# Two adaLN blocks on eight cores: every engine's order and the PSUM banks laid out anew, dummy matmuls left out

## The chip, the cores and the metric

One Trainium2 chip, all 8 cores, one sequence of the batch on each core and no traffic between cores. The metric is the device time in microseconds of the slowest core for one execution.

## What is computed

Two transformer-like blocks on x (8 x 1024 x 128), each block a state space mixer and then a mixture of experts, both behind a layer norm with adaptive scale and shift. Cut to what matters:

```python
mod = (silu(L0_c) @ L0_wmod).reshape(8, 6, 1, 128)      # sa, ca, ga, sb, cb, gb
h = layernorm(x) * (1 + ca) + sa
# block 0, mixer: 256 inner channels, 16 states, causal convolution of 4 taps
xc, z = split(h @ W_in); xc = silu(conv(xc) + conv_b)
dt_raw, B, C = split(xc @ W_x, [1, 17])
dt = softplus(dt_raw @ W_dt + b_dt); A = -exp(A_log)
state = exp(dt * A) * state + dt * B * xc                # over 1024 steps
y = (sum over states of state * C + D * xc) * silu(z)
x = x + ga * (y @ W_out)
# block 0, experts: 8 experts, all computed, the two best of a softmax kept, plus a shared one
x = x + gb * moe(layernorm(x) * (1 + cb) + sb)
# block 1, mixer: 128 channels, 16 states, 3 taps, C applied after the sum over the states
# block 1, experts: 8 linear experts with bias, the two best of a softmax kept
```

## The kernel before

The sequence of a core is cut into chunks: four of 256 positions for block 0 (`E0`), and 128, 256, 256, 256, 128 for block 1 (`E1`). Channels and states are laid over the 128 partitions. A state group of a chunk is one index `p` (64 in block 0, 16 for each chunk) or `q` (40 in block 1, 8 for each chunk).

Block 0, for each p: `exp0(p, i)` on ScalarE makes the decay `da` (L983, two instructions), `product(p)` on VectorE makes `u` = dtx * B into PSUM (L1169), `scan0(p, i)` on VectorE runs the recurrence (L1184, two instructions), `hc(p)` on GpSimd multiplies with C (L851), and TensorE sums over the states (`sums0`, L1529). After two p, `carry0` on VectorE copies the last column of both states (L1192); the next chunk starts from it. Block 1, for each q: `exp1` on ScalarE (L997), `u1` on GpSimd (L872), `scan1` on VectorE (L1205), sums on TensorE (L1542), `carry1` (L1213).

Before its first p, a chunk needs a chain over all engines: layer norm (`stats`, `aggr`, `var_eps` on VectorE; `rstd`, `shift` on GpSimd, L820 and L825; `norm` and `hT` on ScalarE, L912 and L927), the convolution with the input projection on TensorE (`xs0`, L1462), a SiLU (L938), `xdbl0` (L1485, L951), `dtpre0` (L1494), a softplus on ScalarE (`abs0`, `softexp0`, `softln0`: L960, L965, L970), `dt0` on VectorE (L1151), `dtx0` on GpSimd (L836), and then stores of dt and dtx to DRAM and loads of them spread over the partitions (SyncE, L650 and L660). `gates` on VectorE (L1107 to L1114) and `fold_out0`, `fold_moe0`, `fold_blk1` on GpSimd (L794, L800, L806 to L812) work the adaptive gates into weights.

After a chunk's sums: `ygate0`, output projection, `residual0`, the second layer norm, router logits, `route` (18 small dependent VectorE instructions in block 0, L1344 to L1365; 17 in block 1, L1340 to L1362), `split` (4 more), experts (`h1`, `cb`, `second0` on TensorE, `silu_h` on ScalarE, `hw0` on VectorE), `residual_moe0`. Block 1 has `cy`, `gate1`, `residual1`, its own route, `combT1` and `bias1`, and `mix1` (L1312, 64 instructions), which adds the experts' outputs to x.

What sets the order: `tasks()` lists all tasks of each engine, and `plan()` (L337) sorts them by the numbers in `PLANNED` (L161). Each engine runs its own list in that order, and every task waits on semaphores for what it needs, so a task that waits holds up all that stands behind it on its engine. The buffers between the engines are rings: u has 2 places, h 4, da 6 in block 0; in block 1 da and u have 3 each. A ring's place must be free before it is written, so ScalarE can be at most 5 state groups ahead of the scans in block 0.

TensorE's results outside u and b_rep go through four PSUM banks. `BANKS` (L325) says for each use, in TensorE's order, which bank it takes; `claim` (L1390) waits until the last holder of that bank is done with it. `KEEP_WARM` (L330) gives for each such use a number of matmuls of the identity with itself that are run ahead of it into the claimed bank and never read (`keep_warm`, L1385):

```python
def keep_warm(b):
    for _ in range(next(claims)):
        pe.matmul(mm[:, b, 0:P], ident[:], ident[:], start=True, stop=True)
```

They are 84 in all. Twelve more (`warm_up`, L1402) stand at the start.

ScalarE has to load a function table (`ACT_TABLE_LOAD`) when its work goes from SiLU to the exponential and logarithm or back.

Of the kernel before, what the change touches and what calls it, by code (L numbers as in the profile page):

```python
# [92 lines left out]
def tasks():  # L93
# [57 lines left out]
    for f in range(2):  # L151
        for c in range(N1 if f else N0):
# [25 lines left out]
        "constants_rest": (71,),  # L178
        "w_conv0": (43,),
        "diag_d": (125,),  # L180
        "fold_out0": (155,),
        "fold_moe0": (161,),
        "w_conv1": (142,),
        "fold_blk1": (187,),
        "rstd": (33, 111, 117, 132, 604, 886, 1184, 1478, 993, 1295, 1498, 1727, 1547, 1845, 1924, 2137, 2191),
        "shift": (41, 124, 131, 140, 612, 893, 1192, 1485, 1012, 1303, 1511, 1745, 1553, 1852, 1931, 2145,
# [47 lines left out]
    "dve": {
        "mods_a": (63,),
        "mods_b": (149,),
        "neg_a": (82,),
        "gates": (128,),
# [1520 lines left out]
```

How the kernel before makes its waits and increments, by code:

```python
        def wait(engine, s, n):  # L527
            if n > 0:
                engine.wait_ge(s, n)
# [103 lines left out]
            def rows0(c):  # L634
                sp.wait_ge(s_xdbl0, c + 1)
                sp.dma_start(rows0_d[c], xdbl[1:1 + 2 * NS, c % 2, 0:E0[c]]).then_inc(s_rows0[c % 2], 16)
# [1 line left out]
            def c0(c):  # L639
                n = SHI * E0[c]
                src = rows0_d[c][NS:2 * NS, :].rearrange("(a i) t -> a (i t)", a=SLO)
                sp.wait_ge(s_rows0[c % 2], done(c))
                wait(sp, s_hc, PC0 * (c - 1))
                sp.dma_start(c_rep[:, c % 2, 0:n], src.unsqueeze(0).broadcast_to([R, SLO, n])).then_inc(s_c0[c % 2], 16)
# [2 lines left out]
                def f(c, m):  # L648
                    sp.wait_ge(s_ready, c + 1)
                    sp.dma_start(dst[c][m], src[:, m, 0:E0[c]]).then_inc(s_done[c % 2][m], 16)
# [3 lines left out]
                def f(c, m):  # L654
                    n = KPH * E0[c]
                    sp.wait_ge(s_stored[c % 2][m], done(c))
                    wait(sp, s_used, PC0 * (c - 1))
                    rows_in = src[c][m].rearrange("(r k) t -> r (k t)", k=KPH)
                    sp.dma_start(dst[:, c % 2, n * m:n * m + n], rows_in.unsqueeze(1).broadcast_to([R, SLO, n])
                                 ).then_inc(s_done[c % 2][m], 16)
# [2 lines left out]
            def free_steps1(c):  # L664
                wait(sp, s_da1, PH * (c - 1))
                wait(sp, s_u1, PH * (c - 1))
                if c % 2:
                    sp.wait_ge(s_da0, PC0 * (N0 - 1))
```

## Time and profile before

| | |
|---|---|
| median of 3 runs | 354.64 us (351.77 to 358.4) |
| the profiled execution | 351.0 us |
| its span on the slowest core (core 5) | 349.2 us |
| spans of the 8 cores | 341.2 to 349.2 us |
| busy: TensorE, VectorE, ScalarE, GpSimd | 257.8, 290.8, 192.2, 169.1 us |
| instructions | 4747 |

The span runs from the first to the last instruction of a core; 1.8 us of the execution lie outside it. Idle time is given in the rows with what ended it, and "L1184" is line 1184 of the kernel.

### The profile page before, as it was taken

Reading aid. Unit: us, or ns where it says so; the run is one execution under the profiler, and the core shown is the slowest. Engines: PE = TensorE matmul, PEld = TensorE weight load, DVE = VectorE, ACT = ScalarE, POOL = GpSimd, SP = SyncE. Lnnn points to the kernel's source line nnn. Section 1 sums busy time; section 2 is a strip of 40 time slices with the busy share of each in tenths; the row PEclk is TensorE's granted clock in tenths of the full one; section 3 lists DMA queues with packets and bytes.
Section 4 is the critical chain, followed back from the end, with each engine's and each line's share of the span. In section 5 each row is a group of like instructions: output and inputs, shape, how many; then the busy total and the mean of one; then the engine's idle time right before and its main releaser. Section 6 shows DMA issues by size and latency. Waiting matters only on the chain. (4 is left out here: it accounts for less than half of the span.)

```text
span 349.2 us, 4747 instructions; the slowest of 8 cores (341.2 to 349.2 us)
## 1 busy us (share of the span) xinstructions
PE 257.8 (74%) x1366; PEld 171.3 (49%) x1366; DVE 290.8 (83%) x722; ACT 192.2 (55%) x393; POOL 169.1 (48%) x197
## 2 busy tenths in 40 slices
PE   6699996769789677956786598869165691865984
PEld 6476684336455447633674465748043461322532
DVE  1330069999999999999999999778999669997796
ACT  4226396477666757578487358784456472431300
POOL 2866127555764553465474464255754236552100
PEclk9565889756895579986799889988759698556799
DMA  6942554401630192000210000614100062000000
GB/s 145 281 105 66 179 180 159 150 4 60 200 103 4 23 267 74 3 0 0 78 33 0 0 2 1 186 44 140 59 1 0 32 198 98 0 2 0 17 16 23
DMA packets 12748, 25.58 MB, mean 73 GB/s; under 512 B 1673, under 2 KB 7473, under 8 KB 12594
## 3 DMA queue, kind: packets, MB, share of 16 engines
q1 hardware_dynamic: 12722, 25.28, 24.7%
q8 instruction: 11, 0.18, 0.2%
q14 instruction: 15, 0.12, 0.1%
HBM read 21.41 MB, written 3.87 MB: 72 GB/s over the span
## 5 line engine op out<-in xcount | busy, mean ns | idle before, releaser
L851 POOL TENSOR_TENSOR sums<-h,c_rep 128x512 f32<-128x512 f32 x64 | 80.9, 1270 | 72.6 <-DVE h L1184 66.4
L983 ACT ACTIVATE da<-dt_rep,pack_mix 128x256 f32<-128x256 f32 x128 | 57.1, 499 | 37.4 <-DVE h L1184 37.3
L1184 DVE TENSOR_TENSOR_SCAN h<-da,carry,u 128x256 f32<-128x256 f32 x96 | 67.3, 727 | 0.0
L1205 DVE TENSOR_TENSOR_SCAN sums<-da,carry,u 128x256 f32<-128x256 f32 (+1 forms) x64 | 52.0, 857 | 2.0 <-issue 1.9
L1169 DVE TENSOR_TENSOR u<-dtx_rep,b_rep 128x512 f32<-128x512 f32 x64 | 43.0, 676 | 8.6 <-DMA dtx_rep<-dtx 8.6
L1388 PE MATMUL mm<-ident 128*128 128x128 f32 x168 | 31.8, 335 | 18.5 <-DVE ddx L1157 5.2
L1388 PEld LDWEIGHTS mm<-ident 128*128 128x128 f32 x168 | 26.8, 235 | 26.9 <-DVE ddx L1157 6.0
L872 POOL TENSOR_TENSOR u<-rep 128x256 f32<-128x256 f32 (+1 forms) x24 | 23.4, 975 | 18.9 <-DVE sums L1205 18.9
L872 POOL TENSOR_TENSOR u<-dtx_rep,dt_rep 128x512 f32<-128x512 f32 x16 | 22.2, 1397 | 17.9 <-DVE sums L1205 12.0
L820 POOL TENSOR_TENSOR rstd<-var_eps,neg_half 128x2 f32<-128x2 f32 (+1 forms) x17 | 12.4, 730 | 35.1 <-DVE neg_mean L1144 35.1
L1529 PE MATMUL mm<-sums,state_sum 128*32 128x256 f32 x256 | 22.0, 473 | 9.3 <-POOL sums L851 9.2
L997 ACT ACTIVATE da<-rep,pack_mix 128x128 f32<-128x128 f32 (+1 forms) x48 | 18.5, 428 | 16.7 <-DVE sums L1205 16.6
L1542 PE MATMUL mm<-sums,state_sum 128*32 128x256 f32 (+1 forms) x160 | 14.1, 470 | 16.2 <-DVE sums L1205 16.2
L1462 PE MATMUL mm<-hA,w_conv 128*128 128x256 f32 x64 | 22.9, 519 | 3.9 <-POOL w_conv L774 3.9
L1583 PE MATMUL mm<-hB,pack_moe 128*128 128x256 f32 x80 | 23.5, 425 | 0.5 <-ACT sg L1010 0.5
L1607 PE MATMUL mm<-pack_moe,hw 128*128 128x128 f32 x144 | 21.7, 298 | 2.3 <-DVE hw L1256 2.3
L890 ACT ACT_TABLE_LOAD x18 | 23.1, 1283 | 0.3
L1607 PEld LDWEIGHTS mm<-pack_moe,hw 128*128 128x128 f32 x144 | 20.0, 211 | 5.3 <-DVE hw L1256 3.7
L1679 PE MATMUL mm<-pack_blk,hB 128*128 128x512 f32 x32 | 21.3, 794 | 0.0
L1184 DVE TENSOR_TENSOR_SCAN h<-da,u 128x256 f32<-128x256 f32 x32 | 19.4, 661 | 2.1 <-ACT da L983 2.1
L1312 DVE SCALAR_TENSOR_TENSOR x<-mm,comb,x 128x128 f32<-128x128 f32 x64 | 20.1, 345 | 1.2 <-PE mm L1679 0.7
L912 ACT ACTIVATE xn<-x,shift,rstd 128x128 f32<-128x128 f32 x32 | 14.0, 485 | 12.1 <-POOL shift L825 11.9
(179 smaller groups left out, 503.7 us busy)
## 6 DMA issues: line engine op xcount, KB each, us to landing
dt_rep<-dt SPq DMA_DIRECT2D x8, 512.0 KB, 5.4
dtx_rep<-dtx SPq DMA_DIRECT2D x8, 512.0 KB, 5.8
...
```

The source lines that it names most:

```text
L851: pool.tensor_tensor(sums0[:, p % SP0, :, 0:n], h[:, p % HP, :, 0:n], v, ALU.mult).then_inc(s_hc, 1)
L872: pool.tensor_tensor(u1[:, q % UP, :, 0:n], b_rows, dtx_k.unsqueeze(1).to_broadcast([P, 2, n]), ALU.mult).then_inc(s_u1, 1)
L890: act.preload_act_table_set("natural_log_exp_and_others")
L983: ins = act.activation(da0[:, p % DP0, i, 0:n], dt_rep[:, c % 2, n * k:n * k + n], ACT.Exp, scale=a0[:, k, s:s + 1])
L1169: dve.tensor_tensor(u[:, p % UB, :, 0:n], dtx_rep[:, c % 2, n * k:n * k + n].unsqueeze(1).to_broadcast([P, 2, n]), b_rep[:, ip, :, 0:n], A ...
L1184: ins = dve.tensor_tensor_scan(h[:, p % HP, i, 0:n], da0[:, p % DP0, i, 0:n], u[:, p % UB, i, 0:n], carry0[:, ring, i:i + 1] if c else 0.0 ...
L1205: ins = dve.tensor_tensor_scan(sums1[:, q % SP1, i, 0:n], da1[:, q % DP1, i, 0:n], u1[:, q % UP, i, 0:n], carry1[:, ring, i:i + 1] if c el ...
L1388: pe.matmul(mm[:, b, 0:P], ident[:], ident[:], start=True, stop=True)
L1462: pe.matmul(v[:, CW * m:CW * m + n], w_conv0[:, k, P * m:P * m + P], hA[:, o:o + n], start=(k == 0), stop=False)
L1529: ins = pe.matmul(v[R * k:R * k + R, CW * m:CW * m + n], state_sum[:], sums0[:, (KPH * b + k) % SP0, i, 0:n], start=False, stop=(ip == IP ...
L1583: ins = pe.matmul(v[:, CW * k:CW * k + n], w1[:, 2 * j + k, :], hB[:, A0[c]:A0[c] + n], start=True, stop=True)
L1607: ins = pe.matmul(acc[:, D * i:D * i + D], src[:, P * i:P * i + P], w2[:, e, :], start=(e == 0 and i == 0), stop=(e == NE), skip_group_che ...
```

## The change

All numbers of `PLANNED`, for the five engines, are replaced. They were sparse numbers up to 2385 and are now places in the order (0, 1, 2, ...). Tasks, instructions, shapes and rings are the same; what changes is the order on each engine and which of the four banks a use takes. `KEEP_WARM` becomes empty, so the 84 dummy matmuls go; `warm_up` stays.

```diff
-        "dt_store0": (219, 248, 349, 381, 566, 585, 787, 824),
+        "dt_store0": (11, 12, 22, 23, 31, 32, 41, 42),
...
-        "dtx_load0": (261, 285, 393, 410, 604, 622, 830, 840),
+        "dtx_load0": (18, 19, 29, 30, 37, 38, 47, 48),
...
 BANKS = (
-    "01230123023012301230201203023220313013203203201202013203210232121312012020120203023012012302130210100313212310"
-    "231022321012101230312032110313023102120303120303"
+    "00010110220202213200320111010230320232323010013202323212233131022003013020331121123333220100001001312131100033"
+    "102022233313200010233301110200333313211110130200"
 )
...
-KEEP_WARM = (0, 0, 0, 0, 0, 0, 1, 0, 0, 0, 0, 0, 0, 0, 0, 1, 15, 0, 0, 0, 0, 2, 6, 0, 0, 0, 0, 0, 0, 0, 2, 1, 0,
...
-             0, 0, 0, 3, 0, 0, 0, 0, 0, 1, 0, 0, 0, 0, 0, 0, 2, 1, 0, 0, 0, 0, 4, 0, 0, 0)
+KEEP_WARM = ()
```

Line numbers of the changed kernel are 10 lower than those of before from the engines' code on.

**ScalarE at the start.** In the kernel before, from the softplus of chunk 0 to the last piece of that of chunk 1 (xs and zs are SiLUs, da the exponentials of the state groups, dt the softplus):

```order
L960 ACTIVATE dt<-mm 128x512
L890 ACT_TABLE_LOAD
L965 ACTIVATE dt<-dt 128x512
L970 ACTIVATE dt<-dt 128x512
L938 ACT_TABLE_LOAD
L938 ACTIVATE xs<-mm 128x512
L943 ACTIVATE zs<-mm 128x2x256
L927 ACTIVATE hA<-mm,mods 128x256
L943 ACTIVATE zs<-mm 128x2x256
L951 COPY xdbl<-mm 33x256
L890 ACT_TABLE_LOAD
L983 ACTIVATE da<-dt_rep,pack_mix 128x256 x4
```

The same engine in the changed kernel, from the end of the softplus of chunk 0 to the end of that of chunk 1:

```order
L960 ACTIVATE dt<-dt 128x512
L902 ACTIVATE xn<-x,shift,rstd 128x128 x4
L917 ACTIVATE hA<-mm,mods 128x256 x2
L973 ACTIVATE da<-dt_rep,pack_mix 128x256 x12
L902 ACTIVATE xn<-x,shift,rstd 128x128 x2
L928 ACT_TABLE_LOAD
L928 ACTIVATE xs<-mm 128x512
L880 ACT_TABLE_LOAD
L973 ACTIVATE da<-dt_rep,pack_mix 128x256
L941 COPY xdbl<-mm 33x256
L973 ACTIVATE da<-dt_rep,pack_mix 128x256 x9
L950 ACTIVATE dt<-mm 128x512
```

The SiLU of chunk 1 stood ahead of all exponentials of the state groups, and the softplus of chunk 1 among the first six of them; now 12 exponentials stand ahead of the SiLU and 22 ahead of the softplus, with two table loads between.

**VectorE in the steady part of chunk 0.** Before (u is a product, h a scan):

```order
L1184 SCALAR_TENSOR_TENSOR h<-da,u 128x256 x4
L1169 TENSOR_TENSOR u<-dtx_rep,b_rep 128x512
L1192 COPY carry<-h 128x4
L1169 TENSOR_TENSOR u<-dtx_rep,b_rep 128x512
L1184 SCALAR_TENSOR_TENSOR h<-da,u 128x256 x4
```

Now:

```order
L1174 SCALAR_TENSOR_TENSOR h<-da,u 128x256 x2
L1159 TENSOR_TENSOR u<-dtx_rep,b_rep 128x512
L1174 SCALAR_TENSOR_TENSOR h<-da,u 128x256 x2
L1182 COPY carry<-h 128x4
L1159 TENSOR_TENSOR u<-dtx_rep,b_rep 128x512
L1174 SCALAR_TENSOR_TENSOR h<-da,u 128x256 x2
```

Each carry copy now stands right behind the scan that it copies from, and each product right behind the scan that frees its place in the ring of two.

**VectorE at the first route of block 0.** Before, each small instruction stood between scans and products:

```order
L1344 TENSOR_REDUCE mx<-mm 128x2
L1184 SCALAR_TENSOR_TENSOR h<-da,carry,u 128x256
L1169 TENSOR_TENSOR u<-dtx_rep,b_rep 128x512
L1345 TENSOR_TENSOR lgs<-mm,mx 128x16
L1192 COPY carry<-h 128x4
L1169 TENSOR_TENSOR u<-dtx_rep,b_rep 128x512
L1349 SCALAR_TENSOR_TENSOR pick<-lgs,rev 128x16
```

Now the 18 of the route and the 4 of the split stand in one piece, of which these are the first:

```order
L1334 TENSOR_REDUCE mx<-mm 128x2
L1335 TENSOR_TENSOR lgs<-mm,mx 128x16
L1339 SCALAR_TENSOR_TENSOR pick<-lgs,rev 128x16
L1340 TENSOR_REDUCE mx<-pick 128x2
L1341 TENSOR_TENSOR pick<-pick,mx 128x16
L1342 SCALAR_TENSOR_TENSOR lgs<-pick,lgs 128x16
```

All nine routes stand so in the changed kernel.

## Rows read from the trace of the kernel before

**Rows 1.** Stages of core 5: busy time of each engine in each stretch.
```profile
core 5: us, PE busy (x) PEld busy (x) DVE busy (x) ACT busy (x) POOL busy (x), PEclk, DMA share, GB/s
0.00:44.34 44.34, 38.52 (x132) 27.21 (x133) 8.54 (x36) 16.55 (x29) 22.89 (x59) 0.73 0.56 153
44.34:206.71 162.37, 123.31 (x697) 83.13 (x695) 159.79 (x338) 108.04 (x215) 90.62 (x81) 0.79 0.24 72
206.71:282.00 75.29, 52.19 (x342) 37.85 (x342) 63.43 (x154) 46.91 (x96) 35.05 (x35) 0.82 0.20 59
282.00:323.10 41.10, 25.14 (x116) 13.36 (x116) 38.36 (x102) 16.90 (x45) 19.54 (x20) 0.68 0.16 53
323.10:349.20 26.10, 18.63 (x80) 9.70 (x80) 20.71 (x96) 3.81 (x10) 1.02 (x4) 0.89 0.06 19
```

**Rows 2.** Waits of VectorE: line, releaser, us in total, times, longest.
```profile
DVE dt L1151 <- ACT dt L970: 9.4, 1, 9.4
DVE u L1169 <- DMA dtx_rep<-dtx: 8.6, 1, 8.6
```

**Rows 3.** VectorE's timeline at the start: start, us, instruction, idle before.
```profile
35.07 0.69 DVE L1151 SCALAR_TENSOR_TENSOR dt<-mm,dt 128x512 f32<-128x512 f32 x1 [9.36 <-ACT dt L970]
...
44.34 1.29 DVE L1169 TENSOR_TENSOR u<-dtx_rep,b_rep 128x512 f32<-128x512 f32 x2 [8.57 <-DMA dtx_rep<-dtx]
47.70 2.42 DVE L1184 TENSOR_TENSOR_SCAN h<-da,u 128x256 f32<-128x256 f32 x4 [2.08 <-ACT da L983]
...
59.98 2.41 DVE L1184 TENSOR_TENSOR_SCAN h<-da,u 128x256 f32<-128x256 f32 x4
```

**Rows 4.** The other engines at the start: ScalarE, GpSimd, TensorE.
```profile
32.45 1.28 ACT L890 ACT_TABLE_LOAD   x1
33.75 0.63 ACT L965 ACTIVATE dt<-dt 128x512 f32<-128x512 f32 x1
...
46.69 1.70 ACT L983 ACTIVATE da<-dt_rep,pack_mix 128x256 f32<-128x256 f32 x4
...
25.65 2.62 POOL L800 TENSOR_TENSOR pack_moe<-pack_moe,gates 128x1152 f32<-128x1152 f32 x1
...
35.84 1.26 POOL L836 TENSOR_TENSOR dtx<-dt,xs 128x512 f32<-128x512 f32 x1 [3.58 <-DVE dt L1151]
...
33.73 3.78 PE L1462 MATMUL mm<-hA,w_conv 128*128 128x256 f32 x8
```

**Rows 5.** A carry copy in chunk 0, VectorE and GpSimd.
```profile
62.31 0.67 DVE L1169 TENSOR_TENSOR u<-dtx_rep,b_rep 128x512 f32<-128x512 f32 x1
62.89 0.94 DVE L1192 COPY carry<-h 128x4 f32<-128x4 f32 x1
...
61.31 2.50 POOL L851 TENSOR_TENSOR sums<-h,c_rep 128x512 f32<-128x512 f32 x2 [1.87 <-DVE h L1184]
```

**Rows 6.** VectorE's groups by form: the carry copies of block 0.
```profile
L1192 DVE COPY carry<-h 128x4 f32<-128x4 f32 x24 | 13.5, 563 | 0.0
```

**Rows 7.** A carry copy and a route instruction in block 1, beside GpSimd.
```profile
299.30 0.17 DVE L1213 COPY carry<-sums 128x4 f32<-128x4 f32 x1
299.38 1.30 DVE L1349 SCALAR_TENSOR_TENSOR pick<-lgs,rev 128x16 f32<-128x16 f32 x1
...
299.34 1.30 POOL L872 TENSOR_TENSOR u<-dtx_rep,dt_rep 128x512 f32<-128x512 f32 x1 [1.27 <-DVE sums L1205]
```

**Rows 8.** Route instructions: the first and last that took long, and two back to back.
```profile
115.21 0.86 DVE L1357 TENSOR_TENSOR pick<-pick,mx 128x16 f32<-128x16 f32 x1
...
302.08 1.32 DVE L1351 TENSOR_TENSOR pick<-pick,mx 128x16 f32<-128x16 f32 x1
...
221.15 0.17 DVE L1349 SCALAR_TENSOR_TENSOR pick<-lgs,rev 128x16 f32<-128x16 f32 x1
221.36 0.17 DVE L1350 TENSOR_REDUCE mx<-pick 128x2 f32<-128x16 f32 x1
```

**Rows 9.** Scans and GpSimd's products side by side in block 1.
```profile
233.82 6.36 DVE L1205 TENSOR_TENSOR_SCAN sums<-da,carry,u 128x256 f32<-128x256 f32 x6
...
237.98 1.65 POOL L872 TENSOR_TENSOR u<-dtx_rep,dt_rep 128x512 f32<-128x512 f32 x1 [0.62 <-DVE sums L1205]
```

More of the change, by code:

```diff
@@ L162 @@
     "sp": {
-        "load": (0, 4, 9, 14, 18, 22, 27, 32, 42, 47),
[10 rows of a table removed]
-        "store": (1987, 2174, 2286, 2349, 2385),
+        "load": (2, 0, 3, 1, 4, 9, 8, 6, 5, 7),
[10 rows of a table added]
+        "store": (69, 71, 72, 73, 74),
     },
@@ L177 @@
         "constants": (0,),
[L178 to L186, printed above, removed]
[10 rows of a table removed]
+        "constants_rest": (1,),
+        "w_conv0": (4,),
@@ L197 @@
+        "diag_d": (5,),
+        "fold_out0": (8,),
+        "fold_moe0": (9,),
+        "w_conv1": (6,),
+        "fold_blk1": (14,),
+        "rstd": (2, 10, 12, 15, 37, 58, 81, 105, 54, 78, 95, 117, 123, 131, 138, 150, 153),
+        "shift": (3, 11, 13, 16, 38, 59, 82, 106, 55, 79, 96, 118, 124, 132, 139, 151, 154),
[8 rows of a table added]
     },
     "act": {
-        "silu_c": (42,),
-        "neg_a": (65,),
-        "low_rank": (172,),
-        "norm": (44, 137, 144, 155, 617, 896, 1198, 1492, 1023, 1313, 1514, 1749, 1555, 1859, 1934, 2148, 2200),
[15 rows of a table removed]
@@ L218 @@
[L218 to L225 removed]
[7 rows of a table removed]
+        "silu_c": (0,),
+        "neg_a": (3,),
+        "low_rank": (6,),
@@ L233 @@
     },
     "dve": {
[L235 to L238, printed above, removed]
-        "stats": (21, 64, 68, 74, 583, 865, 1155, 1464, 973, 1272, 1485, 1705, 1537, 1818, 1911, 2123, 2181),
-        "aggr": (27, 72, 79, 81, 593, 875, 1165, 1470, 981, 1281, 1491, 1713, 1541, 1830, 1917, 2130, 2185),
-        "var_eps": (30, 78, 84, 85, 601, 883, 1170, 1474, 990, 1290, 1494, 1718, 1543, 1833, 1920, 2134, 2187),
-        "dt0": (211, 341, 558, 779),
-        "ygate0": (545, 825, 1122, 1438),
@@ L244 @@
-        "residual0": (575, 855, 1147, 1457),
-        "shared": (925, 1228, 1454, 1680),
-        "hws": (932, 1237, 1461, 1685),
-        "residual_moe0": (964, 1264, 1480, 1697),
-        "product": (296, 302, 322, 328, 353, 360, 379, 386, 406, 413, 432, 439, 458, 465, 484, 491, 510, 517,
[13 rows of a table removed]
-        "split": (811, 818, 831, 836, 1134, 1137, 1142, 1146, 1335, 1340, 1345, 1352, 1569, 1572, 1575, 1578),
[16 rows of a table removed]
-        "route": (672, 682, 690, 695, 700, 729, 734, 741, 746, 751, 762, 773, 777, 785, 792, 797, 801, 806, 968,
[9 rows of a table removed]
+        "mods_a": (3,),
@@ new lines @@
+        "mods_b": (6,),
+        "neg_a": (4,),
+        "gates": (7,),
+        "stats": (0, 8, 11, 14, 86, 180, 270, 361, 168, 263, 337, 420, 434, 481, 490, 567, 603),
+        "aggr": (1, 9, 12, 15, 87, 181, 271, 362, 169, 264, 338, 421, 435, 482, 491, 568, 604),
+        "var_eps": (2, 10, 13, 16, 88, 182, 272, 363, 170, 265, 339, 422, 436, 487, 492, 569, 605),
+        "dt0": (5, 40, 68, 140),
+        "ygate0": (81, 174, 266, 355),
+        "residual0": (85, 179, 269, 360),
+        "shared": (162, 259, 332, 417),
@@ L289 @@
+        "hws": (163, 260, 334, 418),
+        "residual_moe0": (167, 262, 336, 419),
+        "product": (17, 18, 21, 25, 28, 32, 35, 39, 43, 47, 50, 54, 57, 61, 64, 69, 72, 76, 79, 84, 91,
[13 rows of a table added]
+        "split": (114, 115, 116, 117, 215, 216, 217, 218, 297, 298, 299, 300, 390, 391, 392, 393),
[14 rows of a table added]
+        "route": (96, 97, 98, 99, 100, 101, 102, 103, 104, 105, 106, 107, 108, 109, 110, 111, 112, 113,
[8 rows of a table added]
     },
     "pe": {
-        "warm_up": (10,),
-        "mods_a": (60,),
-        "mods_b": (125,),
-        "gate_rows": (116,),
@@ L313 @@
[L313 to L321 removed]
+        "warm_up": (0,),
@@ new lines @@
+        "mods_a": (1,),
+        "mods_b": (11,),
+        "gate_rows": (12,),
+        "low_rank": (6,),
+        "xnT": (2, 13, 14, 22, 36, 68, 95, 127, 62, 93, 119, 148, 157, 168, 177, 188, 195),
+        "xs0": (4, 5, 15, 16, 17, 19, 28, 29),
+        "zs0": (3, 24, 31, 32),
+        "xdbl0": (7, 18, 25, 42),
+        "dtpre0": (8, 20, 26, 45),
+        "out0": (35, 63, 92, 125),
+        "combT0": (40, 75, 101, 131),
+        "spread_b": (9, 10, 23, 33, 44, 59, 72, 89),
[9 rows of a table added]
+        "cmat": (67, 115, 124, 165, 166),
```

50 lines of the change are left out of this document (15 added, 35 removed), and 163 rows, old and new, of tables (KEEP_WARM, PLANNED).

## Prediction

> **What bounds the kernel now.** I read the stages first [rows 1]. VectorE is busy 290.9 us of the 349.2. In the long stage from 44.34 to 206.71, block 0, it is busy 159.8 of 162.4 us, so there every microsecond added to its queue or taken from it counts. It is idle elsewhere: 35.8 us before the first product (44.34 less 8.54), 11.9 in 206.71 to 282.00, 2.7 in 282.00 to 323.10, 5.4 in the last 26.1 us. The last three are 20 us of block 1. Then the waits of VectorE [rows 2]: the two long ones are one chain at the start, 9.4 us for the softplus and 8.6 us for the load of dtx. The reader is to see that no other engine is a bound (ScalarE 192, GpSimd 169, TensorE 258 with the dummies in it), and that the others matter by what VectorE waits for and by what they do to its instructions. That second point is in the timelines. A carry copy of four columns, which has no work in it, lasts until GpSimd's multiplication is over: it starts at 62.89 and ends at 63.83, and GpSimd's pair ends at 61.31 + 2.50 = 63.81 [rows 5]. The 24 of block 0 take 563 ns each, 13.5 us in all [rows 6].
>
> **The change part by part.**
>
> *Spacing on VectorE.* An instruction that depends on nothing just issued starts before its predecessor ends: 62.89 against 62.31 + 0.67 = 62.98, 0.09 early [rows 5]. One that depends on its predecessor starts after the end: 221.36 against 221.32, 0.04 late [rows 8]. So putting an instruction behind the one that it waits for costs 0.13 us. By the order, 32 products of block 0 now stand so, none before: +4.2 us.
>
> *Carries.* All 24 of block 0 now stand behind the scan that they wait for, and that scan also releases GpSimd's multiplication. Who is first? GpSimd starts 0.08 after what releases it (35.84 against 35.07 + 0.69 [rows 3, 4]), VectorE 0.04 after. A copy that started 0.04 ahead of GpSimd ran in 0.17, and the instruction behind it, which started 0.04 after GpSimd, ran until GpSimd was done, 1.30 [rows 7]. So the copy should get through. It then costs 0.04 + 0.09 + about 0.06 = 0.19, where it now costs 0.56 less the overlap of 0.09, 0.47: 24 x 0.28 = 6.7, -6.7 us. Bounds: from -6.7 to +26 (a rival, below).
>
> *Routes.* 173 small instructions (9 routes and 4 splits). Where they stand between scans and meet nothing they cost what lies between two starts, about 0.07; back to back 0.21 [rows 8]. By the order 44 of them stand behind another one before and 164 now. 120 x 0.14 = +16.8 us if none were held up before. But 23 were, between the first at 115.21 and the last at 302.08 [rows 8], for 0.6 to 1.2 us each, 21 us in all by the distance between starts. Now GpSimd runs dry while VectorE routes, since it waits for scans: one hit for each piece in block 0, up to three in block 1, where its ring is three deep. Block 0, three routes within the stage: 66 x 0.21 + 3 x 0.7 = 16.0 against 12.9 now, +3. Block 1 (107 instructions, 26.8 us now): 22.5 plus 7 hits of 1.1 = 30.2, +3.4; the bounds are no hit, -4.3, and three in each of five pieces, +12.
>
> In block 1 a hit isn't all loss. When scans and GpSimd's products overlap, both slow down: six scans take 6.36 us, 1.06 each, and the product 1.65 instead of 1.30 [rows 7, 9], against about 0.6 for a scan in block 0 (2.42 for four [rows 3]). GpSimd's work costs VectorE time whatever stands beside it. I take +3 for both together.
>
> *Chains.* residual, stats, aggr and var_eps now follow each other at once, and shared and hws: 47 such neighbours against 5. 42 x 0.13 = +5.5, half of it in each block.
>
> *The start.* Now: dt at 35.07, dtx loaded at 44.34, first scan 47.70, and the scans of the seventh group at 59.98 [rows 3]. In the new order the gates' matmuls no longer stand between the convolution and dt; the constants stand ahead of the first rstd and zs ahead of xs, which takes some of it back. I put dt at 33. But c_rep's load and both dt loads now stand ahead of the dtx load in SyncE's queue, so the first product comes at 43 to 45. Then the layer norm of chunks 1 and 2 stands on ScalarE ahead of the first exponential, behind gates and fold_moe0 (2.62 us [rows 4]) on GpSimd: I work out 44.5 for the exponential and 45.5 for the first scan, 2 us earlier than now. That is given back. The dt of chunk 1 stands on VectorE ahead of the seventh group's scans, and on ScalarE its softplus stands behind 22 exponentials (about 0.41 each: 1.70 for four [rows 4]), a layer norm 0.9, two table loads of 1.28, a SiLU, a copy: 9 + 0.9 + 2.6 + 0.6 + 0.4, and its own 1.9: 15.4 after 44.5, 60 if TensorE keeps up. Its convolution starts at 44 from rest, at the low clock (eight matmul records 3.78 us [rows 4]), so I say 62. VectorE would be there at 57 (first scan plus six groups of 2). So the seventh group starts at 62 instead of 60: +2 us. Bounds: -3 (no stall) to +6.
>
> Each switch of tables costs the 1.28 us of its load: the load at 32.45 ends at 33.73 and the next work starts at 33.75 [rows 4]. The Trainium skill (ScalarE: Activation LUTs, What ACT_TABLE_LOAD costs) adds a drain of about 1.38 us to each switch; the trace shows none here. By the page the two switches would put the seventh group at 64.8 and the whole 2.8 us higher, 362; I go by the trace. In all, the orders count 36 loads before and 50 now, 18 us more on an engine with 157 us of slack.
>
> *TensorE.* The 84 dummies take no time where TensorE waits anyway. What they do to its clock is open: the granted clock is 0.68 to 0.89 of full speed in the stages after the first [rows 1]. Nothing of the order makes TensorE faster at the points where VectorE waits. In block 0 residual0 follows ygate0 by one to two groups and residual_moe0 follows hws by a scan (0.66) in two chunks: +2 us of new stalls (0 to 6). Block 1 has better spacing: dt1(1) moves ahead of the end of block 0, so the second chunk's loads are there in time. Of its 20 us idle I keep 12: -8 (-12 to +4).
>
> *Sum.* Start +2, products +4.2, carries -6.7, routes and overlap +3 and +3, chains +5.5, stalls of block 0 +2, idle of block 1 -8: +5.0. The profiled execution took 351.0 us, 3.6 below the median of the runs. 351.0 + 5.0 = 356.0, and in terms of the median 354.6 + 5 = 359.6; I say 359.
>
> **Rivals.**
>
> *It lands faster.* The waits are what the new order was laid out against, and they go: the start without its stall -3, no new stalls in block 0, no hits for routes in block 1 (-4.3) and +1 in block 0, idle of block 1 20 to 8, -12. With +4.2, -6.7, +5.5: -15.3, about 340. For it: 20 us of idle in block 1 lie open, and the carry collisions were a plain fault. Against it: VectorE was full for 162 us, and the new order only puts dependent instructions side by side there.
>
> *TensorE becomes what VectorE waits for.* Without dummies, and with work in bursts, it is at the low clock where it matters: sums, output projection and experts take twice as long at the end of each chunk. Block 1's idle 24 instead of 12, block 0's stalls 6 instead of 2: 359 + 16 = 375. It decides when the clock of the last three stages falls from 0.82, 0.68 and 0.89 [rows 1] to below 0.65. For it: gaps of a few us on TensorE are followed by slow matmuls already now. Against it: 84 short matmuls in 349 us are few, and they didn't prevent 0.68.
>
> *GpSimd wins at the carries.* If the scan's end reaches GpSimd first, each copy waits out a multiplication, 1.27 + 0.1 instead of 0.19: 24 x 1.18 = 28, so 387. It decides at a lead of 0.04 us. The Trainium skill (SBUF — State Buffer, SBUF: two separate sides) says that whichever of the two starts first has the shared port pair for its whole instruction; rows 7 show both outcomes. By that the lead alone decides, and it is small against the start times' own accuracy.
>
> **How the numbers follow.** Forecast 0.42 (own range 352 to 366), faster 0.25, TensorE 0.20, GpSimd at the carries 0.07, the rest 0.06 for what I haven't seen. A measurement of this kernel can tell about 2%, 7.1 us, from no change. Faster than 347.5: most of the faster rival, 0.25 with a little of the rest. Slower than 361.7: the two slow rivals 0.27 and a fifth of the forecast, 0.08, make 0.35. Within: 0.40. The range must reach into both sides: 340 to 375 leaves out the carries' rival and the far ends.
>
> **What would show it.** The carries' group at 0.15 to 0.25 us each instead of 0.56; if over 1, GpSimd won. Route instructions at 0.21 from start to start. VectorE waiting for ScalarE's softplus (dt, second time) around 57 to 62, for 3 to 6 us; without this wait the start is wrong. First scan near 45.5. VectorE's busy time in block 0 about the same as now. TensorE's granted clock near 0.75. The forecast is wrong if block 1's idle time is above 20 us or below 6, or if the seventh group starts before 58.

## The result and the profile after

The changed kernel takes 375.6 us, median of 4 runs (375.1 to 375.9), against 354.3 us for the kernel before (351.8 to 358.4): ratio 1.064, 95% interval 1.053 to 1.074. The forecast was 359.0 us, range 340 to 375; it came out slower by three times what can be told from no change, just outside the range, and at the price that the text gave to a rival, "TensorE becomes what VectorE waits for" (375). In some executions the cores of one die run longer at a lower granted clock, whatever the kernel; the ratios leave these out, and the runs e9 and e14 below were profiled in such a one, so their rows in the table carry no verdict.

Line numbers of the changed kernel are those of the kernel before less 10. First its stages, of core 4, the slowest, with the same columns and bounds by the same events as [rows 1]: first product, first scan of block 1, last scans.

```profile
core 4: us, PE busy (x) PEld busy (x) DVE busy (x) ACT busy (x) POOL busy (x), PEclk, DMA share, GB/s
0.00:42.14 42.14, 28.11 (x100) 21.44 (x100) 10.20 (x35) 12.42 (x21) 18.87 (x54) 0.70 0.64 185
42.14:225.80 183.66, 141.70 (x682) 92.21 (x682) 161.53 (x350) 135.63 (x247) 96.13 (x89) 0.71 0.21 68
225.80:300.00 74.20, 48.98 (x261) 30.75 (x260) 62.46 (x144) 44.54 (x87) 34.83 (x32) 0.68 0.17 56
300.00:348.60 48.60, 25.55 (x114) 12.79 (x116) 42.99 (x113) 17.48 (x46) 20.52 (x22) 0.64 0.05 16
348.60:374.00 25.40, 16.98 (x52) 7.58 (x44) 19.37 (x82) 2.55 (x7) 0.74 (x2) 0.63 0.05 14
```

The reader is to see that VectorE's busy time in block 0 hardly moved (161.5 against 159.8 us) while its idle time there went from 2.6 to 22.1 us. Of the 22.1 us some 6 are small gaps, 0.04 us in the mean, between an instruction and the one that depends on it, which the forecast counted as spacing and not as waits. Block 0 now ends 19.1 us later (225.8 against 206.7), the scans of block 1 take 6.4 us more (122.8 against 116.4), the tail 0.7 less: 24.8 us, the whole difference of the two spans. Then the waits of VectorE in block 0 (line, releaser, us in total, times, longest):

```profile
DVE dt L1141 <- ACT dt L960: 5.5, 1, 5.5
DVE hw L1246 <- issue: 3.7, 5, 1.4
DVE mx L1334 <- PE mm L1554: 1.7, 2, 1.4
DVE x L1217 <- PE mm L1543: 1.6, 2, 0.8
...
DVE x L1217 <- PE mm L1597: 0.7, 1, 0.7
DVE hw L1246 <- PE mm L1583: 0.4, 1, 0.4
```

The first is the wait that was forecast; the others shown are for TensorE, 8.5 us in all, where the kernel before had 0.5 us of them. "hw <- issue" is one of them too, as the timeline at an expert of chunk 2 shows (L1583 is the broadcast of an expert pair's weights, L1597 the second layer, L1246 VectorE's multiplication by the broadcast):

```profile
202.65 0.69 DVE L1246 TENSOR_TENSOR hw<-h_act,mm 128x512 f32<-128x512 f32 x1
...
203.48 2.04 PE L1597 MATMUL mm<-pack_moe,hw 128*128 128x128 f32 x8 [0.93 <-DVE hw L1246]
...
205.46 1.94 PE L1519 MATMUL mm<-sums,state_sum 128*32 128x256 f32 x16
...
207.32 0.61 PE L1583 MATMUL mm<-combT,pick_row 96*128 96x256 bf16 x2
...
208.03 0.69 DVE L1246 TENSOR_TENSOR hw<-h_act,mm 128x512 f32<-128x512 f32 x1 [1.42 <-issue]
...
208.77 1.78 PEld L1597 LDWEIGHTS mm<-pack_moe,hw 128*128 128x128 f32 x8 [1.32 <-DVE hw L1246]
```

VectorE's multiplication starts 0.10 us after the broadcast ends (207.32 + 0.61 = 207.93). The broadcast stands on TensorE behind the second layer of the pair before (8 matmuls in 2.04 us, at a granted clock of 0.50 from 202 to 209 us, which is the lower level of 1.2 GHz), and that waited for VectorE's multiplication before it. So each turn is a ring: multiplication, second layer, broadcast, multiplication. In this turn 16 matmuls of the sums over the states (1.94 us) stand in it too, between the second layer and the broadcast. The timeline at the start, ahead of the seventh group:

```profile
42.14 1.29 DVE L1159 TENSOR_TENSOR u<-dtx_rep,b_rep 128x512 f32<-128x512 f32 x2 [0.78 <-DMA dtx_rep<-dtx]
42.99 3.75 PE L1452 MATMUL mm<-hA,w_conv 128*128 128x256 f32 x8
...
44.68 1.26 DVE L1174 TENSOR_TENSOR_SCAN h<-da,u 128x256 f32<-128x256 f32 x2 [1.24 <-ACT da L973]
47.87 0.17 DVE L1182 COPY carry<-h 128x4 f32<-128x4 f32 x1
47.92 1.27 POOL L841 TENSOR_TENSOR sums<-h,c_rep 128x512 f32<-128x512 f32 x1 [0.26 <-DVE h L1174]
52.83 1.28 ACT L880 ACT_TABLE_LOAD   x1
54.12 0.51 ACT L973 ACTIVATE da<-dt_rep,pack_mix 128x256 f32<-128x256 f32 x1
...
61.97 0.69 DVE L1141 SCALAR_TENSOR_TENSOR dt<-mm,dt 128x512 f32<-128x512 f32 x1 [5.54 <-ACT dt L960]
62.58 1.25 DVE L1174 TENSOR_TENSOR_SCAN h<-da,u 128x256 f32<-128x256 f32 x2
```

And the carry copies of block 0, as a group by form, against 13.5 us and 563 ns in [rows 6]:

```profile
L1182 DVE COPY carry<-h 128x4 f32<-128x4 f32 x24 | 4.1, 169 | 0.8
```

### The profile page after: what moved, and what is told of

Its sections match the earlier page's. It is cut to its first block and busy times, and to the rows that moved or that the text cites. A ratio compares the mean times of both kernels' runs of the same rounds, so it can differ in the third digit from the quotient of the medians.

```text
span 374.0 us, 4451 instructions; the slowest of 8 cores (367.8 to 374.0 us)
## 1 busy us (share of the span) xinstructions
PE 261.3 (70%) x1198; PEld 164.8 (44%) x1198; DVE 296.6 (79%) x722; ACT 212.6 (57%) x407; POOL 171.1 (46%) x197
## 5 line engine op out<-in xcount | busy, mean ns | idle before, releaser
L973 ACT ACTIVATE da<-dt_rep,pack_mix 128x256 f32<-128x256 f32 x128 | 55.7, 498 | 9.7 <-DVE h L1174 9.3
L1195 DVE TENSOR_TENSOR_SCAN sums<-da,carry,u 128x256 f32<-128x256 f32 (+1 forms) x64 | 55.4, 920 | 1.0 <-DVE carry L1203 0.9
L1597 PE MATMUL mm<-pack_moe,hw 128*128 128x128 f32 x144 | 30.2, 375 | 14.4 <-DVE hw L1246 9.6
L1597 PEld LDWEIGHTS mm<-pack_moe,hw 128*128 128x128 f32 x144 | 26.0, 271 | 21.6 <-DVE hw L1246 14.7
L1573 PE MATMUL mm<-hB,pack_moe 128*128 128x256 f32 x80 | 29.8, 519 | 3.3 <-ACT h_act L1017 1.5
L1519 PE MATMUL mm<-sums,state_sum 128*32 128x256 f32 x256 | 26.1, 532 | 6.9 <-POOL sums L841 6.9
L1669 PE MATMUL mm<-pack_blk,hB 128*128 128x512 f32 x32 | 28.2, 1013 | 2.0 <-DVE x L1217 1.0
L1439 PE MATMUL mm<-ident,xn 128*128 128x128 f32 x32 | 9.5, 389 | 28.0 <-ACT xn L902 26.8
L1532 PE MATMUL mm<-sums,state_sum 128*32 128x256 f32 (+1 forms) x160 | 12.5, 445 | 18.5 <-DVE sums L1195 9.6
L1573 PEld LDWEIGHTS mm<-hB,pack_moe 128*128 128x128 f32 x80 | 19.4, 264 | 9.1 <-ACT h_act L1017 2.5
L1452 PE MATMUL mm<-hA,w_conv 128*128 128x256 f32 x64 | 22.1, 504 | 0.0
```

The costliest lines, as they stand in the source:

```text
L973: ins = act.activation(da0[:, p % DP0, i, 0:n], dt_rep[:, c % 2, n * k:n * k + n], ACT.Exp, scale=a0[:, k, s:s + 1])
L1195: ins = dve.tensor_tensor_scan(sums1[:, q % SP1, i, 0:n], da1[:, q % DP1, i, 0:n], u1[:, q % UP, i, 0:n], carry1[:, ring, i:i + 1] if c el ...
L1519: ins = pe.matmul(v[R * k:R * k + R, CW * m:CW * m + n], state_sum[:], sums0[:, (KPH * b + k) % SP0, i, 0:n], start=False, stop=(ip == IP ...
L1573: ins = pe.matmul(v[:, CW * k:CW * k + n], w1[:, 2 * j + k, :], hB[:, A0[c]:A0[c] + n], start=True, stop=True)
L1597: ins = pe.matmul(acc[:, D * i:D * i + D], src[:, P * i:P * i + P], w2[:, e, :], start=(e == 0 and i == 0), stop=(e == NE), skip_group_che ...
L1669: pe.matmul(v, hB[:, o:o + P], w_e1[:, 4 * hh:4 * hh + 4, :].rearrange("p e d -> p (e d)"), start=True, stop=True).then_inc(s_exp1, 1)
```

## The experiments

Two numbers say more than the whole time, because the first scan starts anywhere from 42 to 48 us on the cores of one run of the kernel before, with the landing of the loads. They are read on all eight cores of the profiled execution: block 0 from its first scan's start to its last scan's, and from there to the last scan of block 1. The table is worked out from the first and last start of the scans' two lines; in brackets the span over the cores.

```
kernel                                   median us   block 0, us           block 1, us
before                                   354.3       157.6 (157.1-157.9)   116.2 (115.2-117.1)
changed                                  375.6       177.9 (175.0-180.5)   122.9 (122.5-123.1)
e1  before, no dummies                   355.1       158.1 (157.6-158.6)   116.7
e2  changed, 84 dummies                  382.6       182.8 (181.3-186.5)   120.6
e3  before, carries behind scans         353.4       156.6 (155.8-158.1)   115.8
e4  changed, dt(1) later                 378.6       179.9 (178.3-181.5)   122.0
e5  changed, banks by first free         375.8       176.5 (174.3-179.7)   122.2
e6  changed for 13 scans, then before    354.4       161.0 (159.5-162.6)   116.5
e7  changed for 59 scans, then before    357.5       161.4 (160.2-166.1)   117.2
e8  changed for 99 scans, then before    364.4       170.4 (168.4-172.6)   117.5
e9  changed, 28 products later           375.4       176.1 (168.7-179.8)   122.7
e10 changed, broadcasts ahead            367.9       174.1 (173.3-175.1)   117.1 (116.8-117.2)
e11 before, then changed in block 1      359.6       158.4 (157.9-158.7)   123.2 (121.4-124.6)
e12 before, 26 products forward          353.8       159.4 (159.2-159.6)   116.4
e13 changed, 40 dummies at the start     378.8       176.3 (174.2-178.4)   122.3
e14 e10 and e13 in one                   369.7       174.8 (173.1-178.4)   117.7
e15 before, broadcasts behind            364.7       161.2 (159.4-162.1)   124.6 (123.3-127.1)
e16 e6, carries, 40 dummies              353.2       159.1 (158.6-159.7)   116.0
e17 e10 and e9 in one                    368.7       173.6 (168.3-178.1)   118.4
e18 e10 with the 84 dummies              373.9       179.1 (178.7-180.0)   116.2
```

The medians are of all executions. The kernel before was timed anew beside each group of runs (353.1 for e1 to e4, 353.0 for e5 to e8, 354.0 for e9 to e12, 351.7 for e13 to e16, 351.1 for e17 and e18); ratios below are to that. In the changed kernel and its variants block 0 differs by up to 5 us from core to core, so a difference of 1 or 2 us in the mean of block 0 says little there.

**The dummies.** e1 is `KEEP_WARM = ()` in the kernel before; e2 gives the changed kernel the 84 dummies, at the claims of the same matmuls.

> The kernel before with its 84 dummy matmuls left out and nothing else changed. Theory A (the clock: TensorE is slower without them, and VectorE waits for it): the granted clock falls from 0.79 to at most 0.74, the time rises by a third or more of the 21 us that the change cost, to 361 us or more. Theory B (the order: the waits come from where the instructions stand): the clock stays within 0.02, the time within 3 us of before, 351 to 357 us. Theory C, the dummies were in the way: faster by 2 to 5 us, since they hold TensorE up by some 0.06 us each and no wait of VectorE depended on their clock.

> The changed kernel with the dummies put back, each number at the claim of the same matmuls as in the kernel before (84 in 30 places). Theory A (clock): the granted clock of 0.70 comes back to 0.75 or more and the time falls by 6 us or more, to 369 us or below. Theory B (order): clock may rise by 0.02 or 0.03, the time stays within 3 us of 375.6. Theory C (in the way): the dummies now stand at claims that had other gaps in front of them, and the time rises by 2 to 5 us.

e1: 355.1 us, ratio 1.003 (0.999 to 1.008), with the granted clock down from 0.77-0.80 to 0.71-0.73. The kernel before doesn't feel this loss of clock. e2: 382.6 us, 7 us slower than the changed kernel though the clock rose; in block 0 it was

```profile
42.00:229.00 187.00, 142.83 (x783) 97.84 (x784) 162.23 (x360) 136.79 (x250) 97.91 (x94) 0.80 0.23 71
```

0.80, above the 0.79 of [rows 1], and block 0 was 5 us longer. So leaving the dummies out is not the loss, and a higher mean clock got in this way is no cure. The dummies cost 7 us here and nothing there, so where they stand TensorE's time is on the path in the changed order and not in the one before. They aren't small: in the kernel before they are 31.8 us of TensorE's busy time, 0.38 us each, not the 0.06 us that the expectation took. What they delay can be read from VectorE's waits in block 0 (means over the cores): those for ScalarE's softplus rose from 3.6 to 7.7 us, those of the residuals for TensorE from 2.1 to 3.4 us.

**Single parts on VectorE.** Edits, in the function that sorts the orders:

```
# e3 (before)
+    for c in range(24):
+        dve.remove(("carry0", (c,)))
+        dve.insert(dve.index(("scan0", (2 * c + 1, 1))) + 1, ("carry0", (c,)))
# e4 (changed)
+    dve.remove(("dt0", (1,)))
+    dve.insert(dve.index(("scan0", (9, 1))) + 1, ("dt0", (1,)))
# e9 (changed); e12 is the reverse, in the kernel before
+    for p in range(4, 64):
+        k = dve.index(("product", (p,)))
+        if dve[k - 1] == ("scan0", (p - 2, 1)) and dve[k + 1][0] == "scan0":
+            dve[k], dve[k + 1] = dve[k + 1], dve[k]
```

> The kernel before with only its 24 carry copies of block 0 moved directly behind the scan that each one waits for, as in the changed kernel. Theory A (collision with GpSimd is what they cost): each copy takes 0.17 us instead of 0.56, the 24 intervals fall from 11.5 us to 2.2, and the time falls by 6 to 9 us, to 345 to 348 us. Theory B (given back): the copies are short, but the block waits for other engines instead and the time stays within 2 us of 354. Theory C: GpSimd wins the start in this surrounding, copies of 1.2 us, time above 365.

> The changed kernel with one instruction of VectorE moved: the multiplication that makes dt of the second chunk stands behind the scans of the tenth group instead of ahead of those of the seventh. Theory A (the stall at 61.97 costs its length): the wait of 5.5 us goes, and the time falls by 4 to 5.5 us, to 370 to 372. Theory B (given back at the second chunk's load or at TensorE, whose bank this instruction frees): a wait of the same sum appears between 62 and 100 us and the time falls by less than 1.5 us.

> The changed kernel with 28 products of block 0 put one scan later on VectorE, so that only 4 of them, not 32, stand directly behind the scan that they wait for. Theory A (spacing counts in full): block 0 falls by 28 x 0.13 = 3.6 us, from 178 to 174.5, and the time by as much. Theory B (VectorE waits for the others anyway, and time freed on it turns into waiting): the products' intervals shrink, the waits grow, block 0 moves by less than 1 us.

> The kernel before with 26 products of block 0 moved forward on VectorE to stand directly behind the scan that they wait for; all else, dummies too, as before. Theory A (0.13 us for each such neighbour, on a VectorE that is full): block 0 takes 27 x 0.13 = 3.5 us more, 161 instead of 157.6, the time rises by 3 to 4 us. Theory B (absorbed, since the instruction behind meets GpSimd at another moment): block 0 moves by less than 1 us either way.

None gave its sum. e3: 353.4 us, ratio 1.001 (0.997 to 1.006); block 0 gained 1.0 us of the 6.7. Its groups in block 0, core 0, show the copies short and route instructions of sixteen columns long:

```profile
L1192 DVE COPY carry<-h 128x4 f32<-128x4 f32 x24 | 4.9, 204 | 0.8
L1361 DVE TENSOR_TENSOR pick<-pick,ex 128x16 f32<-128x16 f32 x3 | 2.7, 914 | 0.0
L1355 DVE TENSOR_TENSOR pick<-pick,rev 128x16 f32<-128x16 f32 x3 | 2.7, 894 | 0.0
L1357 DVE TENSOR_TENSOR pick<-pick,mx 128x16 f32<-128x16 f32 x3 | 2.3, 766 | 0.0
```

GpSimd's multiplications are still there, and another instruction of VectorE runs into them: by the distance between starts the carries fell from 11.5 to 2.9 us (3.7 with the idle time of 0.8 us ahead of them) and the 54 route instructions rose from 10.2 to 14.3; spacing took part of the rest. e12: block 0 rose 1.8 us, half of 3.5, and the time stayed (353.8 us, ratio 0.999, 0.995 to 1.003). e4 was slower by 2 us in block 0; the 5.5 us wait was gone and two others stood in its place:

```profile
68.18 1.26 DVE L1174 TENSOR_TENSOR_SCAN h<-da,u 128x256 f32<-128x256 f32 x2 [2.10 <-POOL sums L841]
...
80.55 0.69 DVE L1141 SCALAR_TENSOR_TENSOR dt<-mm,dt 128x512 f32<-128x512 f32 x1 [5.00 <-ACT dt L960]
```

The stall at the start only showed how late ScalarE was; the next dt shows it as well. e9 gave nothing that can be told from no change: ratio 1.058 (1.051 to 1.065) against the change's 1.064 (1.053 to 1.074).

**Where in the program.** e5 gives every claim the bank that is read out first. e6 to e8 follow the changed order on all engines up to a point and the order before from there; e11 is the other way round. Banks are by first free and there are no dummies in these.

```
+        if FIRST:                      # e6: {"sp": 23, "pool": 24, "act": 44, "dve": 42, "pe": 25}
...
+            first = sorted(todo, key=lambda one: k[one])[:FIRST[engine]]
+            order[engine] = first + [one for one in order[engine] if one not in first]
```

> The changed kernel with its PSUM banks assigned anew: every claim takes the bank whose last holder is read out first, where the change's own table gives a bank to the very next claim in 46 places. Orders are the changed ones. Theory A (banks: TensorE waits for the reader of the matmul just issued, and VectorE for TensorE): block 0, from its first scan to its last, falls from 178 us to 170 or less, the time to 368 or less. Theory B (orders): block 0 within 2 us of 178, the time within 3 us of 375.6.

> All five engines follow the changed order at the start, until the first 13 scans are issued, and the order of the kernel before for all that is left; banks by first free, no dummies. Theory S (the start: layer norm and convolution of the next chunks are pushed behind the first scans, and ScalarE and TensorE are late from then on): block 0 takes 168 us or more instead of 158, the time is above 362. Theory E (the expert phases of chunks 1 and 2 cost the 20 us): block 0 takes 157 to 162 us, the time is 352 to 358. Theory P (a little everywhere): 160 to 163 us.

> The changed order until 59 of the 128 scans of block 0 are issued, the order of the kernel before from there on; banks by first free, no dummies. Theory S: as the run with 13 scans, 168 us or more for block 0. Theory E: 158 to 162. Theory P (in proportion to the scans): 158 + 20 x 59 / 128 = 167 us.

> The changed order until 99 of the 128 scans of block 0 are issued, the order of the kernel before from there on; banks by first free, no dummies. Theory S: 168 to 172 us for block 0. Theory E: 174 or more, since the expert phases of chunks 1 and 2 lie in the changed part. Theory P: 158 + 20 x 99 / 128 = 173 us. Block 1 takes 116 to 118 us, as in the kernel before, by all three, if its 6.6 us more come from its own order; 120 or more if they come from block 0.

> The order of the kernel before through block 0 and for the first 432 of VectorE's 645 steps (the first chunk and a half of block 1), the changed order behind that, on all five engines; banks by first free, no dummies. Theory A (block 1's 6.6 us come from its own order): block 0 takes 158 us and block 1 121 or more, the time 358 to 361. Theory B (they come over from block 0, by what was left late): block 1 takes 115 to 118 us, the time is within 3 us of before.

The banks are no cause (375.8 us). Block 0 loses 3.4 us by the first 13 scans, 0.4 more by 59, 9.0 between 59 and 99, and 6.1 behind that (to the 176.5 us of e5, whose banks follow the same rule; 7.5 to the changed kernel itself). That is theory E in its place, though not all in its size. The first 13 hold the stall at the start; the two last stretches hold the experts of chunks 1 and 2. The first route and most of the experts of chunk 0 lie within the first 59 scans, where next to nothing is lost.

e11: 359.6 us, ratio 1.015 (1.008 to 1.022), which as a whole time isn't clear of 2%; but block 1 takes 121.4 to 124.6 us on the eight cores, against 115.2 to 117.1 before. So block 1 loses its 7 us by its own order, with block 0 as before. How it loses them differs from the ring below: in e11 only 2 of the 16 broadcasts stand behind a second layer, the same two as in the kernel before. Against e1, which has no dummies either, VectorE's idle time in block 1 rose by 1.3 us only (15.5 to 16.8, means over the cores), and 5.2 us are its own time. Its scans lie further apart by 5.1 us in all (55.8 to 60.9), its routes take 5.3 us less, and 13 instructions more stand in block 1, taken out of the tail, which is 1.1 us shorter. The scans of 256 columns with a carry, on the slowest core of e1 and then of e11:

```profile
L1205 DVE TENSOR_TENSOR_SCAN sums<-da,carry,u 128x256 f32<-128x256 f32 x48 | 42.0, 917 | 0.1
...
L1206 DVE TENSOR_TENSOR_SCAN sums<-da,carry,u 128x256 f32<-128x256 f32 x48 | 45.8, 1007 | 0.3 <-DVE carry L1214 0.2
```

**The ring.** e10 moves 12 steps of TensorE in the changed kernel, e15 does the reverse to 14 steps in the kernel before (`<`, and `+ 1` at the insert), both with banks by first free.

```
+    for c in range(4):
+        for j in range(4):
+            if pe.index(("cb", (c, j + 1))) > pe.index(("second0", (c, j))):
+                pe.remove(("cb", (c, j + 1)))
+                pe.insert(pe.index(("second0", (c, j))), ("cb", (c, j + 1)))
```

> The changed kernel with 12 matmul steps of TensorE moved: the broadcast of the next expert's weights stands ahead of the second-layer matmuls of the expert before, as in the kernel before, instead of behind them; banks by first free (which alone changed nothing). Theory A (VectorE waits at the experts because TensorE issues the broadcast only after matmuls that wait for VectorE): the 4.2 us of waits ahead of the 12 hw multiplications of block 0 fall to under 2, and the time by 2 to 4 us. Theory B (closed ring of waits): the waits move to the residuals, and the time changes by less than 1.5 us.

> The kernel before with its 14 broadcasts that stood ahead of the expert before's second-layer matmuls put behind them, as most are in the changed kernel; banks by first free, 84 dummies as before. Theory A (this ring, VectorE's multiplication, second layer, broadcast, VectorE's next multiplication, is a good part of the loss): waits appear ahead of the hw multiplications, block 0 rises by 3 us or more and block 1 by 2 or more, the time to 358 or more. Theory B (it costs only where VectorE comes too early, as in the changed kernel): within 2 us of before, since VectorE has other work between the experts.

e10: 367.9 us, 7.7 less, ratio 1.041 (1.033 to 1.049) against the change's 1.064 (1.053 to 1.074). Block 0 fell by 3.8 us in the mean (2.4 against e5, with the same rule for the banks), block 1 by 5.8 (5.1 against e5), block 1 on every core. The broadcast at the same place no longer waits behind the second layer:

```profile
205.81 0.61 PE L1584 MATMUL mm<-combT,pick_row 96*128 96x256 bf16 x2
206.00 1.29 PEld L1598 LDWEIGHTS mm<-pack_moe,hw 128*128 128x128 f32 x8
...
206.51 0.69 DVE L1247 TENSOR_TENSOR hw<-h_act,mm 128x512 f32<-128x512 f32 x1 [0.79 <-issue]
```

e15: 364.7 us, ratio 1.035 (1.028 to 1.042): 13 us lost by this alone, 3.6 in block 0 and 8.4 in block 1. VectorE's waits in block 1 of core 0 there; ahead of hw the kernel before had 0.4 us of them on this core:

```profile
DVE y L1286 <- PE mm L1544: 5.8, 2, 5.6
DVE lgs L1342 <- PE mm L1566: 3.3, 2, 2.9
DVE hw L1258 <- issue: 3.2, 3, 2.5
DVE hw L1258 <- PE mm L1595: 2.7, 1, 2.7
DVE hw L1273 <- issue: 2.3, 2, 2.1
```

Both directions agree, so the ring is shown to be a cause, worth 7 to 8 us of the changed kernel's 21: 5.1 to 5.8 in block 1 and 2.4 to 3.8 in block 0. It isn't the only cause in block 1. e11 lost as much there without it, and e10, which puts all 16 broadcasts ahead, leaves VectorE less idle time in block 1 (11.8 us) than the kernel before has (14.3), yet block 1 takes 0.9 us more.

**TensorE's clock, and the rest.** e13 puts 40 dummies at the one claim where TensorE idles 8 us (`xnT(0,1)`), e14 adds them to e10, e17 adds e9's products and e18 the 84 dummies to e10; e16 is a version from what looked good.

> The changed kernel with 40 dummy matmuls at one place: ahead of the transposes of the second chunk's layer norm (xnT(0,1)), where TensorE idles 8 us for ScalarE before it starts the second chunk's convolution at 41.58. Theory A (a slow TensorE is on the path of the changed kernel): the first two blocks of eight convolution matmuls take 2.0 us instead of 3.75, the wait ahead of dt(1) falls from 5.5 us to 3.5 or less, the granted clock from 42 to 62 us is 0.85 or more on every core, and block 0 takes 169 to 175 us on all cores instead of 174 to 180. Theory B (orders alone; the clock only goes with the time): the clock rises there, block 0 stays at 174 to 180 us.

> The changed kernel with the broadcasts one expert ahead (as in e10, 367.9 us) and the 40 dummies of the start in one. If the two act at different places, they add: 367.9 less what the dummies alone give. If both act by TensorE's clock (e10's cores were all at 0.89 from 42 to 62 us), the sum is no better than e10, 366 to 369 us.

> The changed kernel with the 12 broadcasts one expert ahead (367.9 us) and the 28 products one scan later as well. In the changed kernel the products alone gave nothing. Theory A (there VectorE waited for the ring anyway; with the ring open its own time counts): block 0 falls by 2 to 3.6 us against the broadcasts alone, from 174 to 171, the time to 364 to 366. Theory B (spacing is never worth its sum, as in the kernel before, where 27 neighbours cost 1.8 instead of 3.5 us): less than 1 us.

> The changed kernel with the 12 broadcasts one expert ahead and the 84 dummies put back at the claims of the kernel before. The dummies cost nothing in the kernel before and 7 us in the changed one. Theory A (they cost where VectorE waits for TensorE through the broadcasts, and nothing where that ring is open): within 2 us of 367.9. Theory B (they cost wherever the order leaves TensorE no slack, at other places too): 371 us or more.

> A version put together from what the runs favoured: the changed order for the first 13 scans, the order of the kernel before for the rest, carries behind their scans, 40 dummies at xnT(0,1) and none elsewhere. Hopeful sum: first scan 1 us earlier than before, block 0 161 (new start) less 1.5 (carries) less 2 (no slow convolution), block 1 and tail as before: 350 to 353 us, at best 1% under before. Rival: the gains give way to each other as the carries' did, and it lands at 353 to 356.

e13 did to the clock what was wanted; on core 2 the stretch from 42 to 62 us was granted 0.99 (0.96 to 1.00 on the eight cores, against 0.76 to 1.00 in the changed kernel) and the convolutions ran at the higher of the two levels, 2.4 GHz:

```profile
42.00:62.00 20.00, 19.25 (x106) 14.75 (x106) 12.77 (x23) 15.21 (x33) 12.37 (x13) 0.99 0.10 34
...
48.31 1.97 PE L1452 MATMUL mm<-hA,w_conv 128*128 128x256 f32 x8 [0.53 <-ACT hA L917]
```

(1.97 us for eight, against 3.75.) The wait ahead of dt of the second chunk fell to 2.3 or 2.4 us on every core. But block 0 fell by 1.6 us only, and the dummies held the first scan back to 48.8 us (mean of the cores, against 44.4), so the time rose to 378.8. e14 added nothing to e10 either (ratio 1.040, 1.030 to 1.051, against 1.041). e17: the products gave nothing even with the ring open (368.7 against 367.9). e18: the 84 dummies cost 6 us with the ring open too, 5.0 of it in block 0, so TensorE's time is on the path there at other places than the broadcasts. The traces name the main one: VectorE's waits for the softplus of the next chunk, whose input TensorE works out. Their mean over the cores in block 0 is 2.8 us in e10 and 9.0 in e18. On core 4, in e10 and then in e18:

```profile
DVE dt L1142 <- ACT dt L961: 2.5, 1, 2.5
...
DVE dt L1142 <- ACT dt L961: 7.7, 3, 3.6
```

e16: 353.2 us, ratio 1.004 (1.001 to 1.008). No version beat the kernel before.

The cores of one run of e17 differ: core 0 went through block 0 in 169.4 us, core 1 in 178.1. Their stretches from 100 to 180 us:

```profile
100.00:140.00 40.00, 28.21 (x174) 19.37 (x175) 39.20 (x79) 35.30 (x64) 23.61 (x22) 0.83 0.28 87
140.00:180.00 40.00, 26.93 (x148) 18.09 (x146) 37.03 (x89) 29.49 (x56) 21.27 (x22) 0.79 0.05 17
...
100.00:140.00 40.00, 30.38 (x172) 19.20 (x171) 38.63 (x83) 32.71 (x56) 21.58 (x20) 0.76 0.24 80
140.00:180.00 40.00, 29.14 (x153) 18.91 (x153) 35.55 (x84) 30.18 (x56) 19.94 (x19) 0.71 0.08 25
```

The first two lines are of core 0, the last two of core 1. The core with the higher clock is the faster, by 9 us. In the kernel before the eight cores agree within 0.8 us in block 0, and within 1 us without the dummies (e1). So in variants of the changed order clock and time go together, which they don't in the old one. Whether the lower clock is the cause of the slower core or its effect is not settled: e13 and e2 raised it and the time rose by 3 and 7 us, but they put dummies in the queue.

## Why the prediction was wrong

- **First product, first scan, the stall, the seventh group:** right in the mechanism, and with some luck in the numbers. Product at 42.1 (43 to 45 said), scan at 44.7 (45.5), seventh group at 62.58 (62), first convolution at the low clock (granted 0.50 from 42 to 47 us). The wait for the softplus was 5.5 us on cores 4 and 7 and 2.5 to 3.5 us on the others (3 to 6 said). dt came at 28.45, not at 33, but the product stood 13.7 us behind it and not 10 to 12, so that two errors cancelled in part. The start cost 2.6 us against +2; e6, which has only this part of the order, 3.4 in block 0. A switch of tables again cost the 1.28 us of its load alone (52.83 + 1.28 = 54.11, the next work at 54.12). By the drain that the Trainium skill adds to each load (ScalarE: Activation LUTs, What ACT_TABLE_LOAD costs) the group would have started at 64.8; the trace decides: no such time stands behind the load, and the group started at 62.58.
- **Carries:** the mechanism was right, the copy started 0.05 us ahead of GpSimd and took 0.17 us; 24 of them fell from 13.5 to 4.1 us. What was wrong was to book it as 6.7 us off the time. e3 measured 1.0 us of it: the copy was one of several things that GpSimd's multiplication could hold up. The same fault is in the products' +4.2 (e12: half of its 3.5, e9: nothing). By the Trainium skill (SBUF — State Buffer, SBUF: two separate sides), of a VectorE instruction that uses the shared port pair and a GpSimd one, whichever starts first has the pair for its whole instruction; with that, the trace agrees (47.87 against 47.92).
- **VectorE's own work in block 0:** +4.2 - 6.7 + 3 + 2.7 = +3.2 forecast. Measured are +1.7 of busy time and some 6 in the small gaps between dependent neighbours, which the +4.2 and +2.7 were to pay for: +8. By the orders about 4 us of that is the third expert phase (three hw multiplications more, and its end), which used to lie in block 1. That move between the blocks wasn't in the sum at all; without it the term is close.
- **"I take ... +2 us of new stalls (0 to 6)" in block 0:** this step failed. Idle time rose by 19.5 us; 5.5 of it is the stall that the start has and some 6 are small gaps, so that new waits for TensorE are 8 us against 2, beyond the range. I bounded it by two neighbours on VectorE (ygate and residual, hws and residual) and never laid TensorE's order beside VectorE's.
- **"Of its 20 us idle I keep 12: -8 (-12 to +4)" in block 1:** this failed too. The idle time of its three stretches is 23.4 us, not 12 (11.7 + 5.6 + 6.0), and its end comes 5.7 us later than before relative to block 0, not 2.2 earlier. The idle time above 20 us is one of the two signs of being wrong that the forecast named. Without the small gaps (2 us before, 6 now) the waits hardly moved, 17.7 to 17.3 us. I reasoned from one load that comes sooner; e11 shows that the block's own order decides, e10 and e15 that the ring is a part of it.
- Together: block 0 with the start +19.1 against +7.2, the rest +5.7 against -2.2; the differences, 11.9 and 7.9, are the 19.8 us between +5.0 and +24.8. Of the 11.9 some 6 are the new waits, some 5 VectorE's own work with what moved in from block 1, and 0.6 the start.
- **"Nothing of the order makes TensorE faster at the points where VectorE waits":** true, and half the question. The order makes it later: 12 of the 16 broadcasts that follow another pair of experts stand behind its second layer, where 2 did before.
- **The rival at 375 us:** its mechanism, TensorE as what VectorE waits for, is what happened, but not for its reason. It had the missing dummies as the cause; e1 and e2 rule that out. Its point of decision, the clock of the last three stages below 0.65, was met in two of three (0.68, 0.64, 0.63). In the old order e1's kernel lost nearly as much clock, to 0.71 to 0.73 in the whole span, without loss of time. That its 375 is the measured time is luck.
- **Open:** opening the ring gives back 5.1 to 5.8 us in block 1 and 2.4 to 3.8 of block 0's 20 (means over the cores). Some 3 of block 0's lie in the start and about 4 are moved work. By VectorE's own rows the 20.3 us of block 0 are 3.6 of waits for the softplus, 3.1 more ahead of the hw multiplications, about 4 of other waits (residuals, the first instruction of the routes), some 6 of small gaps and 3 of longer or additional instructions. The other waits and the gaps were not taken off one by one (e9 took most of the products' gaps off and gained nothing that can be told), so how much of the time each is worth is open. In block 1 the scans lie further apart, 57.2 us before and 64.0 now; e11 shows this part without the ring, but no run isolates it.
